# Applying the source counts of a graph layer in ten pieces a half in place of eleven

**Profiler page.** One profiled execution on the slowest core, in us unless ns is written; L12 is line 12 of the kernel. 1 busy time (PEld: TensorE's weight loads), 2 busy tenths in 40 slices (PEclk: granted clock), 3 DMA queues, 4 the chain that ended last, 5 costly groups with the idle time before them and its releaser, 6 DMA issues.

```text
span 732.7 us, 22864 instructions
## 1 busy us (share of the span) xinstructions
PE 648.1 (88%) x9314; PEld 591.7 (81%) x9314; DVE 608.3 (83%) x1159; ACT 460.5 (63%) x954; POOL 264.4 (36%) x196
## 2 busy tenths in 40 slices
PE   3699967979889979999999999699999999998995
PEld 2477866869778969989989888598899899898895
DVE  7585796769999877999999898488899989898872
ACT  3147797638556646766767666366667667676672
POOL 2212000210444664636636548374466375000000
PEclk9999998989999989999999999799999999999998
DMA  6871624535564864755855466466657656754400
GB/s 196 280 246 43 192 81 120 168 124 170 172 198 153 266 217 138 235 198 185 277 190 162 152 207 212 154 194 218 206 171 245 209 192 217 231 189 149 139 15 18
DMA packets 81511, 130.58 MB, mean 178 GB/s; under 512 B 12100, under 2 KB 25126, under 8 KB 81303
## 3 DMA queue, kind: packets, MB, share of 16 engines
q1 hardware_dynamic: 73230, 115.79, 47.7%
q0 software_dynamic: 7200, 12.39, 6.0%
q10 hardware_dynamic: 974, 0.90, 0.5%
HBM read 125.80 MB, written 3.23 MB: 176 GB/s over the span
## 4 chain that ended last, share of the span: by engine, by line
DVE 28%; PE 28%; issue 7%; POOL 2%; DVEq 2%; DMA 1%; ACT 0%; POOLq 0%
PE x_ps L801 14%; DVE key_hot L944 8%; DVE row_hot L944 8%; PE win_ps L678 6%; PE count_ps L789 6%; DVE onehot L910 3%; POOL x_gathered L613 2%; DVE sums_e L934 2%; DVEq L921 2%; DMA x_gathered<-in_x_dram,x_index 1%; PE win_ps L685 1%; DVE y L995 1%; DVE place L916 1%; DVE stats L1016 1%; DVE y L990 1%
## 5 line engine op out<-in xcount | busy, mean ns | idle before, releaser
L801 PE MATMUL x_ps<-x_parts,counts 128*125 128x256 f32 x2254 | 391.5, 301 | 6.5 <-ACT counts L1535 6.4
L1538 ACT CAST counts<-count_ps 128x490 fp32r<-128x490 f32 x552 | 321.9, 604 | 110.4 <-PE count_ps L789 107.9
L801 PEld LDWEIGHTS x_ps<-x_parts,counts 128*125 128x125 f32 x2254 | 299.7, 189 | 9.8 <-ACT counts L1535 9.8
L613 POOL DMA_INDIRECT x_gathered<-in_x_dram,x_index x144 | 211.9, 1471 | 227.1 <-PE count_ps L789 181.0
L789 PE MATMUL count_ps<-key_hot,row_hot 125*128 125x98 bf16 x2875 | 216.7, 209 | 20.6 <-ACT counts L1538 12.1
L944 DVE TENSOR_TENSOR row_hot<-iota_bf,row 125x3200 bf16<-125x3200 bf16 x115 | 209.1, 1818 | 18.5 <-PE count_ps L789 11.6
L789 PEld LDWEIGHTS count_ps<-key_hot,row_hot 125*128 125x128 bf16 x2875 | 149.4, 98 | 52.0 <-ACT counts L1538 13.7
L944 DVE TENSOR_TENSOR key_hot<-iota_bf,key 125x2500 bf16<-125x2500 bf16 x115 | 167.1, 1453 | 0.0
L678 PE MATMUL win_ps<-edges,onehot 128*32 128x128 f32 x3232 | 104.4, 281 | 8.7 <-DVE sums_e L934 7.9
L678 PEld LDWEIGHTS win_ps<-edges,onehot 128*32 128x32 f32 x3232 | 88.3, 113 | 17.9 <-issue 11.2
L934 DVE TENSOR_TENSOR sums_e<-sums_e,win_ps 128x128 f32 x110 | 31.6, 288 | 65.1 <-PE win_ps L685 27.8
(11 more groups left out here) (218 smaller groups left out, 418.1 us busy)
## 6 DMA issues: line engine op xcount, KB each, us to landing
edges<-in_edge_attr_dram SPq DMA_DIRECT2D x101, 1024.0 KB
resid<-in_x_dram SPq DMA_DIRECT2D x25, 125.0 KB
out_dram<-y SPq DMA_DIRECT2D x25, 125.0 KB
x_gathered<-in_x_dram,x_index POOLq DMA_INDIRECT x144
region<-in_dst_dram ACTq DMA_DIRECT2D x1, 768.0 KB
win_src<-in_src_dram,clipped_int POOLq DMA_INDIRECT x23, 4.1
x_index<-in_src_dram SPq DMA_DIRECT2D x9, 8.0 KB, 6.6
region<-in_L_gnn_W_node_dram SPq DMA_DIRECT2D x1, 64.0 KB
```

Of the source, the lines that this page charges most:

```text
L613: pool.indirect_dma_start(out=x_gathered[:, i, :], out_offset=None, in_=x[:, :], in_offset=bass.IndirectOffsetOnAxis(ap=x_index[:, k, i:i ...
L801: mm = pe.matmul(x_ps[m % 2][0:PB, h * 2 * D:(h + 1) * 2 * D], counts[h][:, b, :], x_parts[:, b, :, :].rearrange("p k d -> p (k d)"), star ...
L1538: ins = act.copy(counts[h][:, :, at - h * PB:at - h * PB + FILL * 2], nodes)
```

**Timings so far.**

| what | value |
|---|---|
| median of three runs | 735.3 us (735.2 to 740.19) |
| profiled execution, its own time | 734.49 us |
| span of the profiled execution | 732.7 us |
| granted TensorE clock, mean | 0.975 |
| TensorE busy | 648.1 us (88%) |
| VectorE busy | 608.3 us (83%) |
| ScalarE busy | 460.5 us (63%) |
| GpSimd busy | 264.4 us (36%) |

**Reference program.**

```python
h = x @ W_node.T + b_node
e = edge_attr @ W_edge.T + b_edge
msg = (h[src] + e) @ W_msg.T + b_msg
s = segment_sum(msg, dst)                      # 6250 nodes
deg = segment_sum(ones, dst)
out = layernorm(x + s / maximum(deg, 1)[:, None], eps=1e-5)
```

**Patch.** The 49 matmuls of a half are cut in ten pieces in place of eleven. Piece p of n takes the blocks from 49p//n to 49(p+1)//n. Eleven pieces have 4, 4, 5, 4, 5, 4, 5, 4, 5, 4 and 5 matmuls, ten have 4 and then nine times 5. The same constant sets behind which fills they stand: the first half of a round stood behind its fills 14 to 24 and now stands behind 15 to 24, the second half stood behind fills 1 to 11 of the next round and now stands behind 1 to 10. The number of matmuls, the waits in the code and the work of the other engines stay.

```diff
 ROUND_FILLS = SEGS * FILLS
 SPLIT = ROUND_FILLS // 2
-PIECES = 11
+PIECES = 10
 XCHUNK = 4
```

**Effect.**

| | before | after |
|---|---|---|
| median | 735.07 us | 743.47 us |
| profiled execution, span | 732.7 us | 744.2 us |
| granted TensorE clock, mean | 0.975 | 0.966 |
| TensorE busy | 648.1 us | 650.5 us |
| VectorE busy | 608.3 us | 609.1 us |

A forecast was written before the change was run, and what follows sets the result against it. TensorE was taken to bound the kernel, only just. +3.6 us in rounds VectorE closes and -2.6 us in the others made about +1 us, less what two stalls absorb: no change, 735.5 us, range 731.5 to 739.5.

The forecast's parts named there:

- the lost gain in rounds that VectorE closes: Between fill 10's counts and slot 3: TensorE 0.7 to 0.8 us shorter, only lengthening its wait there in 11 or so rounds.
- the fixed cost of a piece: TensorE turning from counts to the other product: 0.12 us a piece, 5.4 us for 45, the most the change gives directly.
- the loss for each round: From slot 3 to slot 4's window placing: three more matmuls, 0.33 us lost a round, +3.6 us over 11 VectorE-closed rounds.
- the gain in the other rounds: In the 11 rounds VectorE does not close: fewer pieces save 0.24 us each, -2.6 us in all.
- a slower way that ends at about 744 us: Emptier slot 2 makes VectorE close slack rounds too: 22 rounds lose 0.33 to 0.44 us; slower by over 1%, chance 0.08.

**Why the prediction was wrong.**

The forecast was no change, 735.5 us in 731.5 to 739.5; the change took 743.5 us, 8.4 us more than before.

**The main cause.** A round makes its counts in 25 fills, numbered 0 to 24, five to a slot, and TensorE applies the counts in pieces behind them. With ten pieces the first half of a round no longer has one behind fill 14, the end of slot 2, where TensorE ends up waiting for VectorE anyway; all its 49 matmuls now stand behind fills 15 to 24, where VectorE waits for TensorE. Four matmuls of 0.12 us moved from idle time into the loop. That is 4 to 5 of the 8.4 us; the rest is a lower clock of TensorE behind the waits that this made longer. With only the first half in ten pieces the kernel took 743.1 us; with only the second half in ten it took 734.6 us, that is, nothing was lost. With ten pieces in both halves, but cut and placed so that the two points at which TensorE releases VectorE (the placed windows in slot 4 and the last counts of the next slot 0) came as early as before, the loop near 430 us, from one wait of TensorE at slot 3 to the next, was back at 27.73 us (28.21 after the change) and the kernel at 738.5 us.

**Right: the lost gain in rounds that VectorE closes.** The prediction said that TensorE's earlier arrival at slot 3 would only lengthen its wait there. TensorE's wait for VectorE's sums went from 7.9 to 17.2 us in all and one wait for the one-hots from 1.48 to 2.23 us, as said. Its size was off: it put TensorE 0.7 to 0.8 us shorter between fill 10 and slot 3. Eight matmuls and two pieces left that stretch, 1.1 us by its own prices, and the nine waits for the sums grew by 1.0 us on average.

**Too large: the fixed cost of a piece.** The prediction had 0.12 us for each, 5.4 us for all 45, from two rows rounded to hundredths. The medians over all pieces give 0.09 us, about 4 us for the 45.

**Right in kind, a little small: the loss for each round.** It counted three more matmuls to the window placing of slot 4, 0.33 us. The placing did come 0.33 us later (10.27 instead of 9.94 us behind the addition in slot 3). But there is a second release a little further on, the last counts of slot 0, with five more matmuls in front of it, 0.55 us by the same price. Before the change it came just in time; after it, it set the loop: 28.21 instead of 27.73 us, 0.48 us in place of 0.33. Undoing the first release alone left 28.10 us, undoing the second alone left 28.07 us, undoing both gave 27.73 us. In VectorE's timeline after the change the wait for the placed windows is 0.88 us:

```profile
448.68 0.29 DVE L934 TENSOR_TENSOR sums_e<-sums_e,win_ps 128x128 f32 x1 [0.88 <-PE win_ps L685]
```

**Wrong: the gain in the other rounds.** This is the step of the sum that failed beside the clock. The prediction took the rounds without a visible wait of TensorE at slot 3 for bound by TensorE, and booked 11 times 0.24 us of gain, 2.6 us, for their missing pieces. VectorE had no slack in them. Its timeline before the change, first in a round of the one kind, then in one of the other (start us, us, operation, idle before it and its releaser):

```profile
441.08 0.29 DVE L934 TENSOR_TENSOR sums_e<-sums_e,win_ps 128x128 f32 x1 [0.62 <-PE win_ps L685]
```

```profile
358.66 1.82 DVE L944 TENSOR_TENSOR row_hot<-iota_bf,row 125x3200 bf16<-125x3200 bf16 x1
360.40 1.45 DVE L944 TENSOR_TENSOR key_hot<-iota_bf,key 125x2500 bf16<-125x2500 bf16 x1
361.77 0.28 DVE L934 TENSOR_TENSOR sums_e<-sums_e,win_ps 128x128 f32 x1
```

At 441 us VectorE waits for TensorE's placed windows; at 361 us it comes to them straight from its one-hots and waits for nothing. In such a round a faster TensorE gives nothing back, and no gain came from them. Four of them (from 296, 349, 547 and 600 us, each from the start of slot 3's one-hots on VectorE to the same in the next round) took 25.06 to 25.08 us before the change and 24.86 to 25.29 us after it, 25.14 us on average. VectorE is idle for 1.6 to 1.7 us in each, before and after, and none of these idle times ends at another engine. The stretch of two rounds from 325.8 us, one of each kind, took 52.77 us before and 53.59 us with ten pieces and matmuls without use in TensorE's waits, which kept the clock from falling. That is 0.8 us more, where the prediction's sum for a losing and a gaining round is 0.1 us. Likewise the second half alone in ten drops 22 pieces, 2.0 us at 0.09 us each, and took 1.0011 of the time before (0.9985 to 1.0037) at the same mean clock of 0.975; the whole 2 us would be 0.9973. From 239 us to the wait near 630 us the kernel with ten pieces and filled waits lost 4.7 us (395.3 against 390.7 us); the whole prediction had +1.

**Missed: the clock.** The prediction named the longer waits and stopped there, as if idle time cost nothing; the sum has no term for it. It came to 3 to 4 us. Behind waits of about 2 us the granted clock fell to 1.2 GHz at four places, and the 32 matmuls that follow took 1.35 to 1.90 us in three of them instead of 1.08. The spans that hold the dips were 1.59, 1.13 and 1.54 us longer than in the kernel whose waits were filled with useless matmuls, for the three that can be compared, 4.3 us together. That kernel took 740.5 us with 12 us more TensorE work, 3 us less than the change itself. Over all executions the mean granted clock was 0.975 before the change, 0.966 after it and 0.975 with the filled waits; by the slope within each kernel (0.29 us for each us at 1.2 GHz, an estimate) the 14 us more at 1.2 GHz are 4 us. The Trainium skill, page "TensorE: Matmul & The Clock Gate", section "Loop structure matters more than you think", says that the loop nest decides whether matmuls keep the high clock; in its bad example each pass waits long for a transfer and the matmul behind the wait runs slow. The trace agrees in kind, with 1.90 us for what took 1.08, though the wait here was for VectorE and took 2.10 us. Not each long wait did it: after the change one of 2.75 us near 211 us, one of 2.40 us near 531 us and one of 1.99 us near 585 us were followed by full speed, and with the second half alone in ten a wait of 1.32 us near 405 us was followed by a dip, where the kernel before had 1.48 us and none. What tells them apart stays open.

**The sum as it came out.** About 4 to 5 us from the loops (4.7 us between 239 and 630 us of a trace), in place of the forecast's 3.6 less 2.6, and 3 to 4 us from the clock, in place of nothing, make the 8.4 us. The prediction had named a slower way that ends at about 744 us, every round losing 0.33 to 0.44 us. Its time was close, partly by luck: only the rounds with a wait at slot 3 lost, not all 22, and the clock made up the rest.

**What to carry to other kernels.**

When two engines release each other in a loop, work costs by where it stands between the releases: taken from the stretch where its engine waits it saves nothing, and put into the stretch where the other engine waits it costs all of its length. A round in which an engine shows no wait isn't proof that this engine bounds it; look whether the other one has any idle time of its own before booking a gain. And a longer wait of TensorE is not free even off the path: compare the mean of the same matmuls behind it, and the granted clock, with the kernel before.

**What the runs showed of the hardware.**

Behind waits of 1.99 to 2.23 us, in a kernel where TensorE is otherwise nearly solid, the granted clock stood at 1.2 GHz for some 3 us at four places, three of them the same in a second trace of the change. It isn't a matter of the wait's length alone: 2.75 us passed without a dip, 1.32 us once had one. Filling eleven such waits with matmuls of no use removed these dips and gave back 3 us of 743. Going from the small bf16 matmuls to the wide ones and back costs TensorE about 0.09 us each time: a piece takes 0.558, 0.674 and 0.792 us with four, five and six matmuls.
